# Head maxima subtracted inside PSUM by TensorE in an attention and feed-forward kernel, mixing one slot later and in float32

## What was changed

- The negated maxima of the heads of a tile are transposed by PE, copied by ACT to a float32r tile, and a matmul with a 0/1 matrix (head_of, built in the setup by POOL) adds them to the scores where they stand in PSUM.
- The exponential is then two instructions of ACT per tile (924 and 308 columns) without bias or sum; DVE sums the heads with two reductions and takes one reciprocal; POOL multiplies in two instructions.
- The split of the probabilities and of the folded values into high and low parts is gone: both are float32, and mixing is one float32 matmul per 128 keys instead of three float32r ones.
- The transposes of the first eight blocks of probabilities move from the end of their slot into the next slot, ahead of the transposed maxima. The order in a slot on PE becomes: scores with a hidden tile between, transposed probabilities, transposed maxima, first part of the mixing, shift, the rest.
- y is normalised by ACT, with a bias that POOL computes; on POOL, y and silu go ahead of the probabilities.

```diff
@@ -361,9 +367,20 @@
         def seg(g):
             return SEG_START[g] * PAIR, SEG_PAIRS[g] * PAIR
 
+        def part_of(i):
+
+            return ((0, 12, 0, 2), (12, 4, 2, 3))[i]
+
         def heads(g):
 
             return slice(2 * SEG_START[g], 2 * (SEG_START[g] + SEG_PAIRS[g]))
+
+        def fold_done(eng, b, n):
+
+            if n >= VO_ACT:
+                wait(eng, vo_act, b, n - VO_ACT, NFOLD - VO_ACT)
+            else:
+                wait(eng, fold_lo, b, n, VO_ACT)
 
...
@@ -456,6 +473,14 @@
             pool.wait_ge(const_step, 2)
             pool.memset(bo_place[:, HK % P:HK % P + 1], 1.0).then_inc(consts, 1)
             pool.wait_ge(consts, CONSTS)
+            pool.memset(smax[:, :, :], 0.0).then_inc(head_step, 1)
+            pool.memset(head_raw, 1.0).then_inc(head_step, 1)
+            pool.wait_ge(head_step, 2)
+            pool.affine_select(out=head_raw, in_=head_raw, compare_op=ALU.is_ge, fill=0.0, base=0,
+                               pattern=[[1, HK]], channel_multiplier=-NK).then_inc(head_step, 1)
+            pool.wait_ge(head_step, 3)
+            pool.affine_select(out=head_raw, in_=head_raw, compare_op=ALU.is_ge, fill=0.0, base=NK - 1,
+                               pattern=[[-1, HK]], channel_multiplier=NK).then_inc(head_step, 1)
 
 
             pool.wait_ge(small_ready, 1)
...
@@ -501,18 +526,22 @@
                     wait(pool, z_scale_sb, f, 0, 1)
                     pool.tensor_tensor(Z[:, j, :], Z[:, j, :], zmax[:, :], ALU.mult).then_inc(z_scaled, 1)
 
-                def normalise(t, g):
-
-                    wait(pool, rec_ready, b, 3 * t + g, 3 * NT)
-                    c0, w = seg(g)
-                    e = E[:, t % 2, c0:c0 + w].rearrange("p (h k) -> p h k", k=NK)
-                    r = srec[:, t % 2, heads(g)].rearrange("p (h o) -> p h o", o=1).to_broadcast([P, w // NK, NK])
+                def normalise(t, i):
+
+                    wait(pool, rec_ready, b, t, NT)
+                    h0, nh, _, _ = part_of(i)
+                    e = E[:, t % 2, h0 * NK:(h0 + nh) * NK].rearrange("p (h k) -> p h k", k=NK)
+                    r = srec[:, t % 2, h0:h0 + nh].rearrange("p (h o) -> p h o", o=1).to_broadcast([P, nh, NK])
                     pool.tensor_tensor(e, e, r, ALU.mult).then_inc(probs_ready, 1)
 
                 def y_scale(t):
                     wait(pool, y_var_ready, b, t, NT)
                     pool.tensor_tensor(y_rstd[:, t % 2, :], y_var[:, t % 2, :], minus_half[:, 0:1], ALU.pow)\
                         .then_inc(y_veps, 1)
+                    wait(pool, y_veps, b, t, NT)
+                    pool.tensor_tensor(pool_carrier[:, 2 + NF + t % 2:3 + NF + t % 2], ones[0:1, 0:1], ones[0:1, 0:1], ALU.mult)
+                    pool.tensor_scalar(y_nb[:, t % 2, :], y_mv[:, t % 2, 0:1], -1.0, y_rstd[:, t % 2, :],
+                                       ALU.mult, ALU.mult).then_inc(y_bias, 1)
 
                 def gated(t):
 
...
@@ -537,9 +566,14 @@
                         scaled(j)
                 if attend:
                     for s in range(NT + 2):
+                        if s >= 2:
+                            y_scale(s - 2)
+                            gated(s - 2)
+                        if feed and 1 <= s <= NF // 2:
+                            silu(2 * s - 2)
                         if s < NT:
-                            for g in range(3):
-                                normalise(s, g)
+                            for i in range(2):
+                                normalise(s, i)
                         if feed:
                             for j in POOL_AT.get(s, []):
                                 scaled(j)
@@ -547,12 +581,6 @@
                             dequantised_rows(1)
                         if s == 0 and not first:
                             row_rstd(0, b, 1)
-                        if s >= 2:
-                            gated(s - 2)
-                        if feed and 1 <= s <= NF // 2:
-                            silu(2 * s - 2)
-                        if 1 <= s <= NT:
-                            y_scale(s - 1)
                         if s == NT - 1:
                             row_rstd(1, b, 0)
                     row_rstd(1, b, 1)
...
@@ -657,19 +685,29 @@
 
                     wait(act, fold_filled, b, n, NFOLD)
                     if n >= VO_ACT:
-                        nc.scalar.activation(vo_hi[:, FOLDS[n][1], :], fold_bank(n)[:, 0:D], ACT.Copy).then_inc(vo_high_act, 1)
+                        nc.scalar.activation(vo_sb[:, FOLDS[n][1], :], fold_bank(n)[:, 0:D], ACT.Copy).then_inc(vo_act, 1)
                     for j in range(NV, NJ):
                         if NQ + tiles_of(j - NV)[-1] == n:
                             value_block(j)
 
-                def exponent(t, g):
-
-                    wait(act, max_done, b, 3 * t + g, 3 * NT)
-                    for h in range(heads(g).start, heads(g).stop):
-                        at = (h - heads(g).start) * NK
-                        last = nc.scalar.activation(E[:, t % 2, h * NK:(h + 1) * NK], pS[:, g, at:at + NK], ACT.Exp,
-                                                    bias=smax[:, t % 2, h:h + 1], accum_out=ssum[:, t % 2, h:h + 1])
-                    last.then_inc(exp_done, 1)
+                def shift_high(t):
+
+                    n = T_USE["m", t]
+                    wait(act, t_filled, b, n, NU)
+                    nc.scalar.activation(shiftT[:, t % 2, :], pT[n % 2][:, 0:P], ACT.Copy).then_inc(t_hi, 1)
+
+                def exponent(t, i):
+
+                    h0, nh, g0, g1 = part_of(i)
+                    wait(act, shifted, b, 3 * t + g1 - 1, 3 * NT)
+                    nc.scalar.activation(E[:, t % 2, h0 * NK:(h0 + nh) * NK].rearrange("p (g c) -> p g c", g=g1 - g0),
+                                         pS[:, g0:g1, 0:nh * NK // (g1 - g0)], ACT.Exp).then_inc(exp_done, 1)
+
+                def y_normalised(t):
+                    wait(act, y_bias, b, t, NT)
+                    yt = y[:, t % 3, :]
+                    nc.scalar.activation(yt, yt, ACT.Identity, bias=y_nb[:, t % 2, :], scale=y_rstd[:, t % 2, :])\
+                        .then_inc(yn_ready, 1)
 
                 def u_normalised(h, n, place):
 
...
@@ -764,19 +802,24 @@
                     if feed and 1 <= s <= NF // 2:
                         middle(2 * s - 2)
                     if attend:
+                        if 1 <= s < NT - 1:
+                            x_high(s + 1)
+                        if 1 <= s <= NT:
+                            p_high(s - 1, 0)
+                            p_high(s - 1, 1)
+                        if s < NT:
+                            shift_high(s)
+                        if 2 <= s <= NT + 1:
+                            y_normalised(s - 2)
                         if s < NT:
                             exponent(s, 0)
-                        if 1 <= s <= NT:
-                            p_high(s - 1, 2)
-                        if 1 <= s < NT - 1:
-                            x_high(s + 1)
-                        if s < NT:
-                            exponent(s, 1)
                             if s == 0:
                                 values_folded(NQ + 1)
+                            if s:
+                                p_high(s - 1, 2)
                             if feed and s == SCALE_AT + 1:
                                 scale_out()
-                            exponent(s, 2)
+                            exponent(s, 1)
                             if s == 0:
                                 values_folded(NQ + 2)
                                 if feed:
@@ -787,13 +830,11 @@
                                     values_folded(n)
                                 if feed:
                                     u_high(1)
+                        elif s == NT:
+                            p_high(s - 1, 2)
                     if feed and 1 <= s <= NF // 2:
+                        half_tanh(2 * s - 2)
                         middle(2 * s - 1)
-                        half_tanh(2 * s - 2)
-                    if attend and s < NT:
-                        p_high(s, 0)
-                        p_high(s, 1)
-                    if feed and 1 <= s <= NF // 2:
                         half_tanh(2 * s - 1)
                     if feed:
                         for j in WIDEN_AT.get(s, []):
...
 
-                def t_low(use, hi, lo):
-                    n = T_USE[use]
+                def x_low(t):
+                    n = T_USE["x", t]
+                    wait(dve, scores_done, b, 3 * (t - 2) + 2, 3 * NT)
                     wait(dve, t_hi, b, n, NU)
-                    nc.vector.tensor_tensor(lo, pT[n % 2][:, 0:lo.shape[1]], hi.bitcast(f32), ALU.subtract)\
-                        .then_inc(t_lo, 1)
-
-                def x_low(t):
-                    wait(dve, scores_done, b, 3 * (t - 2) + 2, 3 * NT)
```

(212 more changed lines are left out.)

4 lines of the change are left out of this document (1 added, 3 removed).

## What the kernel has to compute

```python
# x (4,1024,256), ctx (4,77,256), 16 heads of 64
q = (ln(x) @ Wq + bq); k = (ctx @ Wk + bk); v = (ctx @ Wv + bv)      # split in 16 heads
attn = softmax(q k^T / 8)                                            # 77 keys per head
out = attn v @ Wo + bo + ln(x)
x = x + tanh(g_xattn) * (layernorm(out) * ln_gamma + ln_beta)
# feed-forward: quantised rows and ternary weights, 1024 hidden
h = bit_linear(ln(x), w1); h = depthwise_conv1d(h, conv_w) + conv_b  # 3 taps over the rows
x = x + tanh(g_ffn) * bit_linear(silu(h), w2)
```

## Baseline

| | |
|---|---|
| median of 3 runs | 696.46 us |
| profiled execution | 697.09 us, span 695.3 us |
| busy time PE, DVE, ACT, POOL | 537.5, 540.7, 421.4, 311.9 us |
| mean granted clock of PE | 0.869 of full speed |
| statistics of y (one per slot) in the first turn with both parts, starts | 202.18, 214.85, 227.97, 241.45, 257.12, 276.47, 287.16, 297.33 us |
| the same in the first turn, starts | 72.24, 84.19, 93.71, 106.30, 118.42, 134.53, 144.45, 150.81 us |
| exponentials, 512 of 128x77 | mean 369 ns, and 251 ns for reading the sum |
| low parts of probabilities on DVE (96) | mean 596 ns |
| left tap (28) and halves of the right tap (56) on DVE | mean 1272 and 744 ns |
| low parts of the folded values on DVE (28 of one form) | mean 424 ns |
| maxima of one segment on DVE (96) | mean 578 ns |

### Its profile

One profiled execution on the slowest core, in us unless ns is written; L12 is line 12 of the kernel. 1 busy time (PEld: TensorE's weight loads), 2 busy tenths in 40 slices (PEclk: granted clock), 3 DMA queues, 4 the chain that ended last, 5 costly groups with the idle time before them and its releaser, 6 DMA issues.

```text
span 695.3 us, 10821 instructions
## 1 busy us (share of the span) xinstructions
PE 537.5 (77%) x2991; PEld 452.8 (65%) x2991; DVE 540.7 (78%) x1164; ACT 421.4 (61%) x1498; POOL 311.9 (45%) x351
## 2 busy tenths in 40 slices
PE   5878787877899976876899976678999777648335
PEld 3677676766687865865788865656888657535223
DVE  1376676566889999868889998858799998867977
ACT  1355565465798743756798842558788734647414
POOL 2021436461357763662257843842368733940011
PEclk9989997896999987888999988868999977858756
DMA  7500000011000000121000000030000000010001
GB/s 272 170 2 1 0 2 1 1 30 62 0 2 1 2 1 0 32 89 34 0 0 0 1 0 31 0 123 1 0 0 0 0 0 1 0 61 0 0 0 61
DMA packets 14687, 17.14 MB, mean 25 GB/s; under 512 B 1491, under 2 KB 13610, under 8 KB 14634
## 3 DMA queue, kind: packets, MB, share of 16 engines
q1 hardware_dynamic: 14633, 16.60, 7.1%
HBM read 12.41 MB, written 4.19 MB: 24 GB/s over the span
## 4 chain that ended last, share of the span: by engine, by line
issue 25%; DVE 22%; ACT 18%; POOL 18%; PE 14%; DMA 1%; DVEq 1%; POOLq 0%; SPq 0%; ACTq 0%
ACT E L670 10%; POOL E L510 7%; POOL zmax L496 3%; DVE Z L1053 2%; PE pS L1457 2%; DVE zmax L1079 2%; POOL y_rstd L514 2%; DVE Z L1100 2%; DVE Z L1061 2%; POOL y L523 2%; ACT Z L685 2%; POOL y L521 2%; ACT Z L706 1%; DVE pT_lo L914 1%; DVE stats L961 1%
## 5 line engine op out<-in xcount | busy, mean ns | idle before, releaser
L670 ACT ACTIVATE E<-pS,smax 128x77 f32<-128x77 f32 x512 | 159.5, 369 | 55.5 <-DVE smax L989 55.4
L510 POOL TENSOR_TENSOR E<-E,srec 128x462 f32<-128x462 f32 (+1 forms) x96 | 88.0, 921 | 176.7 <-DVE srec L995 176.6
L670 ACT ACTIVATION_READ_ACCUMULATOR E<-pS,smax 128x1 f32 x512 | 128.3, 251 | 0.0
L1405 PE MATMUL pO<-vo_hi,pT_hi 128*128 128x256 f32 x320 | 95.7, 299 | 12.7 <-DVE pT_lo L914 12.6
L1405 PE MATMUL pO<-vo_lo,pT_hi 128*128 128x256 f32 x320 | 93.3, 292 | 0.0
L1405 PE MATMUL pO<-vo_hi,pT_lo 128*128 128x256 f32 x320 | 93.0, 291 | 0.0
L614 ACT ACTIVATE pT_hi<-pT 128x512 fp32r<-128x512 f32 (+1 forms) x96 | 50.8, 541 | 67.9 <-PE pT L1380 67.3
L1394 PE MATMUL pS<-qk_hi,xT_hi 128*128 128x462 f32 (+1 forms) x192 | 80.0, 421 | 3.2 <-DVE xT_lo L914 3.2
L1380 PE MATMUL pT<-ident,E 128*128 128x128 f32 x320 | 59.0, 311 | 26.0 <-POOL E L510 22.9
L1405 PEld LDWEIGHTS pO<-vo_hi,pT_hi 128*128 128x128 f32 x320 | 63.5, 198 | 16.5 <-DVE pT_lo L914 16.0
L1394 PE MATMUL pS<-qk_lo,xT_hi 128*128 128x462 f32 (+1 forms) x192 | 73.2, 385 | 0.0
(11 more groups left out here) (203 smaller groups left out, 1297.0 us busy)
## 6 DMA issues: line engine op xcount, KB each, us to landing
X<-in_x SPq DMA_DIRECT2D x8, 512.0 KB, 3.6
out<-X SPq DMA_DIRECT2D x8, 512.0 KB, 2.9
E<-in_x SPq DMA_DIRECT2D x3, 512.0 KB, 3.5
Z<-in_L_xattn_Wk SPq DMA_DIRECT2D x1, 1024.0 KB, 5.7
Z<-in_L_xattn_Wv SPq DMA_DIRECT2D x1, 1024.0 KB, 6.5
Z<-in_L_xattn_Wq SPq DMA_DIRECT2D x1, 1024.0 KB, 8.7
wo_sb<-in_L_xattn_Wo SPq DMA_DIRECT2D x1, 1024.0 KB, 6.6
Z<-in_L_ffn_w SPq DMA_DIRECT2D x1, 1024.0 KB, 7.3
```

The costliest lines, as they stand in the source:

```text
L510: pool.tensor_tensor(e, e, r, ALU.mult).then_inc(probs_ready, 1)
L670: last = nc.scalar.activation(E[:, t % 2, h * NK:(h + 1) * NK], pS[:, g, at:at + NK], ACT.Exp, bias=smax[:, t % 2, h:h + 1], accum_out=ssu ...
L1405: last = nc.tensor.matmul(pO[:, 0:D], p_[:, k0 + k, :], v_[:, k0 + k, :], start=(k0 + k == 0 and i == 0), stop=(k0 + k == NKT - 1 and i == 2))
```

## Measured

New time over old: 1.078, so slower.

The changed kernel takes 750.32 us (median of 4 runs, 747.44 to 753.18) against 696.24 us before (median of 4 runs, 695.4 to 696.94): a ratio of 1.078 (95% interval 1.072 to 1.083), 54 us slower. The forecast was 719 us with a range up to 742 us: the side was right, but the forecast loss of 23 us is less than half of the measured one.

What follows compares the result with a forecast made beforehand. The prediction took PE and DVE together to bound the slots with hidden tiles; 38 us there plus about 5 us behind them and in the tail, less about 20 us of relief, gave about +23 us: 719 us, range 692 to 742.

Steps and rivals of the forecast that it cites:

- Slots with hidden tiles are held by PE and DVE, and the shift waits for the maximum behind the right tap: Four slots per turn with hidden tiles: 1.8 us and about 1 us of waits, about 3.2 us more in twelve slots.
- The forecast's own parts: Slots with hidden tiles: about 13.9 us of PE work per tile, 1.8 us waiting for the maximum, about 1 us later.
- Float32 mixing costs PE 1.0 us more per tile: Mixing on PE: ten float32 matmuls make 4.6 us, against 3.6 us for thirty float32r ones.
- The slots behind the hidden ones give about 5 us more: Slots behind those with hidden tiles: DVE waits for the exponential before its sums; with the later tail about 5 us more.
- The value fold, slot 0 and the first turn give 20 us back: Value fold loses its low parts, slot 0 and first turn their long exponentials: about 20 us back over four turns.
- same three terms: Whole kernel: 38 us more in twelve slots with hidden tiles, about 5 us behind them and tail, about 20 us back.
- The strongest way named to the other side: All slots: DVE sets them, its waits fall into free time, 0.9 us less per tile, cheaper folds: 670 us; faster 0.2.

## Looking back

### Why the forecast had the side right and the size wrong

The main cause is the chain through the shift, in the orders in which the engines run their instructions. With the transposed maxima, their copy and the shift matmuls taken out of the changed kernel it took 691.6 us instead of 750.3; with only PE's work for them put back, where nothing waits for it, 701.9 us. So of the 58.8 us that the shift costs, 10.3 are PE's work and 48.4 are its place in the chain, the copy on ACT included: last maximum on DVE, transpose on PE, copy on ACT, four mixing matmuls and three shift matmuls on PE, exponential on ACT, sums on DVE. PE, ACT and DVE each stand still for their link (1.59, 1.32 and 2.09 us in one slot with hidden tiles), and on PE the trace shows other work ready behind it. Before, the exponential waited for its own segment's maximum only and gave the sums itself. The Trainium skill, "TensorE: Matmul & The Clock Gate", section "Step-by-step: what each phase is for", says that matmuls stay in program order and that only weight loads are pulled ahead. By that rule, a transpose that waits holds up the mixing behind it; the trace agrees, with 1.59 us of standing ahead of the transposed maxima, in which the copies of the mixing's operands ended 0.96 us before PE went on.

The shift isn't the only part. Float32 mixing alone, put into the kernel before, took 20 us off (676.5 against 696.9 us). The rest of the change without the shift (mixing one slot later, exponentials in two pieces, sums on DVE, y on ACT, the order on POOL) costs 15 us (676.5 to 691.6 us), and the shift 59 us: 54 us in all. The three are taken one after the other; the 15 us are a difference between two kernels, and no run has that part alone.

Step by step:

- **Slots with hidden tiles are held by PE and DVE, and the shift waits for the maximum behind the right tap: right.** Forecast were 1.8 us of waiting there, about 1 us before the next hidden tile, and 3.2 us more per slot; measured 1.6, 0.86 and 3.27 us (16.37 against 13.1 us). The forecast's own parts (13.9 us of PE's work and the two waits) add up to 16.7 us, 3.6 more than before and not 3.2, so a part of the close hit is luck. That maximum moved ahead of the right tap gave 21 us back with the same work (729.3 us), and a hidden tile moved ahead of some mixing 8 us more (721.3 us).
- **Float32 mixing costs PE 1.0 us more per tile: oversized, and it isn't a loss.** The price was 0.23 us per record (a float32 matmul has two), from the value fold. In the mixing records start 0.215 us apart, so ten matmuls take 4.3 us against 3.6 for the thirty float32r ones, 0.7 us more. Put alone into the kernel before it made it 20 us faster; the work that it takes away is DVE's (540.7 us busy before, 478.5 us with it), and ACT's stays as it was (421.4 and 421.8 us). Only 2 of the 20 us are in the three intervals per turn between slots with hidden tiles, where the forecast had looked.
- **The slots behind the hidden ones give about 5 us more: too small, 9.0 us.** Without the shift these intervals are 5.3 us shorter than before in three turns, so the shift costs 14.3 us in them. The largest piece is one interval per turn, from 10.7 to 15.8 us in the first such turn, in which DVE stood 5.1 us for the exponential ahead of its sums. The shift makes 1.9 us of that growth; without it the interval is still 13.9 us, with 2.3 us of standing. The sums behind the exponential were seen, but with the price of one short wait.
- **The value fold, slot 0 and the first turn give 20 us back: this is the step that failed.** The relief is real: without the shift the start, the first turn and the three stretches from a turn's last tile to the next turn's first take 2.2, 3.5 and 4.6 us less than before, 10 us in all. But the shift was charged only to the twelve slots with hidden tiles and, in a small part, to those behind them, and put at nothing in the first turn and in slot 0. In the same three stretches it costs 3.5, 8.2 and 11.7 us (changed kernel against the one without it), so they came out 13 us longer than before. Each stretch between turns contains one slot with hidden tiles, which the forecast had priced apart, at 3.2 us; without these three, +3 us is left against the forecast's -20. An estimate that gives these three the 2.06 us of shift and the 1.2 us of other growth of their neighbours (14.3 against 13.1 us without the shift) splits the +3 into 14 us of relief and 17 us of shift that the forecast had left out. By the same estimate the 56 us by which the shift lengthens the span (746.0 against 690.3 us) are 25 us in the twelve slots with hidden tiles, 14 us in those behind them and 17 us elsewhere. In the first turn alone DVE waited 20.8 us for exponentials in the changed kernel and 8.6 us without the shift.

The sum was 38 + 5 - 20 = 23 us; what was measured on the same three terms is about 39 + 9 + 3 = 51 us of span. The strongest way named to the other side, that DVE sets all slots and its new waits fall into free time (670 us), comes near what float32 mixing gives by itself (676.5 us), but in the slots with hidden tiles that kernel gained only 0.2 us and not 0.9, and in the whole change 15 us went to the rest and 59 to the shift.

What stays open: the 48 us of the chain aren't split between the wait for the maximum, the copy, the mixing matmuls between transpose and shift, and the late sums outside the hidden slots. The 15 us of the rest weren't taken apart by runs either. In the slots with hidden tiles (14.3 us without the shift, 12.9 with float32 mixing alone) the trace shows 0.86 us of waiting before a hidden tile and 0.2 us before the mixing; the rest isn't shown.

### What to carry to other kernels

A step that is added between a result and its reader can cost waits on every in-order engine it passes through, and not only in the slots where two engines are full: here, by the estimate above, 31 of its 56 us of span lay outside them. Charge it to all stages and credit relief only afterwards. Before a change of several parts is judged, run its parts apart: here three parts were worth -20, +15 and +59 us. When an engine stands for a value, look first at what runs ahead of that value on its producer; one move of a 0.47 us reduction gave 21 us.

### What the runs showed of the hardware

- A float32 matmul of 128x256 has two records on PE, and at full clock these start 0.215 us apart (twelve take 2.75 us with the 0.38 us of the last), against 0.12 us per float32r matmul: one float32 matmul (0.43 us) costs a fifth more than the three float32r ones (0.36 us) that it replaces.
- An exponential on ACT over 924 columns took 0.94 us and over 308 columns 0.43 us, where sixteen of 77 columns with their sums followed each other by 0.30 us, 4.8 us per tile. No run shows what this saving of 3.4 us per tile on ACT is worth by itself; in the slots with hidden tiles of the kernel before ACT was busy 25.3 of 30 us, against 28.3 of PE and 29.0 of DVE.
- The mean granted clock rose from 0.869 to 0.910 while the kernel got slower, so the loss isn't one of clock; in the first turn it was 0.96 against 0.89. Slots with hidden tiles ran at full clock in both.
